# Moving one expert-weight split behind the decays, copying the convolution's halo columns to SBUF, and running the last tile's taps in token halves

### What does this kernel compute?

```python
xz = einsum('bld,ed->ble', x, W_in);  x_inner, z = split(xz, 2)          # 192 channels each
x_conv = silu(depthwise_conv3(x_inner) + conv_b)                         # pad 1, along the tokens
dt = softplus(x_conv @ dt_w.T + dt_b)
A_exp = exp(A * dt)
y = cumsum(x_conv * dt * A_exp, axis=tokens) * A_exp + x_conv * Dp
x1 = layernorm(x + (y * silu(z)) @ W_out.T)
scores = softmax(x1 @ gate_w.T)                                          # 8 experts, best two kept
routed = sum_k weight_k * ((silu(x1 @ w1_k + b1_k) * (x1 @ w3_k + b3_k)) @ w2_k + b2_k)
shared = (silu(x1 @ sw1 + sb1) * (x1 @ sw3 + sb3)) @ sw2 + sb2
out = layernorm(x1 + routed + shared)
```

### What does the change do?

ScalarE's split of the second group of expert weights moves from behind the first softplus to behind the three decays. ScalarE copies the four halo columns from PSUM to SBUF; the taps at the edges read the copy, and the step projection that overwrites the halo's bank waits for the copy and no longer for the last tap. The taps and the silu of AO run in two token halves: first half W0, first half W2, second half W0, second half W2, edge column; ScalarE's silu of the first half waits for the second of these, that of the second half for the last.

```diff
+        halo_sb = sb("halo_sb", [P, 4])
...
-                pe.wait_ge(convolved, 10)
+                pe.wait_ge(halo_copied, 1)
                 step_from(psDC, DT_CC, C, start=True)
-                pe.wait_ge(silu_done, 3)
+                pe.wait_ge(silu_done, 4)
                 steps_to_c()
...
+            def copy_halo():
+                act.wait_ge(halo_projected, 1)
+                act.activation(halo_sb[:], ps_halo, ACT.Copy).then_inc(halo_copied, 1)
...
+            def silu_conv_own(i):
+                at = slice(i * HALF, (i + 1) * HALF)
+                act.wait_ge(convolved, 9 if i == 0 else 12)
+                act.activation(xconv[:, AO, at], conv[:, AO, at], ACT.Silu).then_inc(silu_done, 1)
...
             middle_tap(C)
+            copy_halo()
             silu_conv(AF)
...
-            silu_conv(AO)
+            silu_conv_own(0)
+            silu_conv_own(1)
             act.preload_act_table_set("softplus")
             softplus(AF)
-            high_w13(1)
             softplus(C)
             softplus(AO)
             act.preload_act_table_set("natural_log_exp_and_others")
             decay(C)
             decay(AF)
             decay(AO)
+            high_w13(1)
             high_w13(2)
...
-                dve.wait_ge(halo_projected, 1)
+                dve.wait_ge(halo_copied, 1)
                 dve.wait_ge(convolved, 1)
-                tap(AF, slice(T - 1, T), ps_halo[:, 2:3], W2)
+                tap(AF, slice(T - 1, T), halo_sb[:, 2:3], W2)
...
-                tap(C, slice(0, 1), ps_halo[:, 0:1], W0)
-                tap(C, slice(T - 1, T), ps_halo[:, 1:2], W2)
+                tap(C, slice(0, 1), halo_sb[:, 0:1], W0)
+                tap(C, slice(T - 1, T), halo_sb[:, 1:2], W2)
...
                 dve.wait_ge(middle_done, 3)
-                tap(AO, slice(0, T), psum_A[:, T - 1:2 * T - 1], W0)
+                tap(AO, slice(0, HALF), psum_A[:, T - 1:T + HALF - 1], W0)
                 dve.wait_ge(convolved, 8)
-                tap(AO, slice(0, T - 1), psum_A[:, T + 1:2 * T], W2)
-                tap(AO, slice(T - 1, T), ps_halo[:, 3:4], W2)
+                tap(AO, slice(0, HALF), psum_A[:, T + 1:T + HALF + 1], W2)
+                tap(AO, slice(HALF, T), psum_A[:, T + HALF - 1:2 * T - 1], W0)
+                dve.wait_ge(convolved, 10)
+                tap(AO, slice(HALF, T - 1), psum_A[:, T + HALF + 1:2 * T], W2)
+                tap(AO, slice(T - 1, T), halo_sb[:, 3:4], W2)
...
-                dve.wait_ge(silu_done, u + 1)
+                dve.wait_ge(silu_done, 4 if u == AO else u + 1)
```

More of the change, by code:

```diff
@@ L163, in build @@
         halo_projected, projected, z_projected = sem("halo_projected"), sem("projected"), sem("z_projected")
+        halo_copied = sem("halo_copied")
         middle_done, convolved, silu_done = sem("middle_done"), sem("convolved"), sem("silu_done")
@@ L480, in middle_tap @@
                                bias=const(u, CB)).then_inc(middle_done, 1)
-            convolved_at = (3, 7, 10)
+            def copy_halo():
+                act.wait_ge(halo_projected, 1)
+                act.activation(halo_sb[:], ps_halo, ACT.Copy).then_inc(halo_copied, 1)
+            convolved_at = (3, 7)
             def silu_conv(u):
```

### Where does the old version spend its time?

One profiled execution on the slowest core, in us unless ns is written; L12 is line 12 of the kernel. 1 busy time (PEld: TensorE's weight loads), 2 busy tenths in 40 slices (PEclk: granted clock), 3 DMA queues, 4 the chain that ended last, 5 costly groups with the idle time before them and its releaser, 6 DMA issues.

```text
span 57.2 us, 919 instructions; the slowest of 8 cores (56.1 to 57.2 us)
## 1 busy us (share of the span) xinstructions
PE 51.2 (90%) x308; PEld 41.0 (72%) x308; DVE 40.7 (71%) x103; ACT 33.5 (59%) x56; POOL 23.7 (42%) x34
## 2 busy tenths in 40 slices
PE   2999999999999999999999999999999999996000
PEld 2994364354499999999969788887889989992000
DVE  3000469999267499996988898576899699928940
ACT  4400366979999995003348979627993767930600
POOL 6898000790000499999940000002955566200000
PEclk9999999999999999999999999999999999999975
DMA  0599989883000000000000000000000000000033
GB/s 0 122 297 207 222 261 278 289 298 117 0 0 0 11 0 0 0 0 6 0 0 0 0 0 0 0 0 0 11 0 0 0 6 0 0 0 0 0 91 93
DMA packets 1988, 3.30 MB, mean 58 GB/s; under 512 B 192, under 2 KB 1216, under 8 KB 1984
## 3 DMA queue, kind: packets, MB, share of 16 engines
q1 hardware_dynamic: 1984, 3.25, 19.8%
HBM read 2.99 MB, written 0.26 MB: 57 GB/s over the span
## 4 chain that ended last, share of the span: by engine, by line
PE 88%; DVE 5%; issue 1%; DVEq 1%
PE psC L236 10%; PE psD L236 10%; PE psD L268 5%; PE psD L231 5%; PE psD L229 5%; PE psD L230 5%; PE psA L239 5%; PE psZA L316 4%; PE psA L316 3%; PE psC L249 2%; PE psC L229 2%; PE psC L230 2%; PE psC L231 2%; PE psD L275 2%; PE psD L285 2%; DVE o_tm L830 2%
## 5 line engine op out<-in xcount | busy, mean ns | idle before, releaser
L967 POOL TENSOR_TENSOR h_l<-conv,h_h 128x512 fp32r<-128x512 f32 x2 | 2.6, 1300 | 10.4 <-ACT h_h L556 10.4
L236 PE MATMUL psD<-idle 128*128 128x128 f32 x32 | 5.7, 353 | 1.1 <-DVE idle L616 1.1
L236 PE MATMUL psC<-idle 128*128 128x128 f32 x50 | 6.3, 276 | 0.0
L236 PEld LDWEIGHTS psD<-idle 128*128 128x128 f32 x32 | 5.4, 261 | 1.1 <-DVE idle L616 1.1
L549 ACT ACTIVATE s_act<-psD,lead 128x512 f32<-128x512 f32 x8 | 5.4, 687 | 1.0 <-PE psD L231 0.5
L236 PEld LDWEIGHTS psC<-idle 128*128 128x128 f32 x50 | 5.9, 192 | 0.0
L933 POOL TENSOR_TENSOR decayed_z<-ae,sz 128x512 f32<-128x512 f32 x2 | 2.5, 1276 | 6.3 <-ACT ae L498 6.3
L479 ACT ACTIVATE conv<-psA,lead 128x512 f32<-128x512 f32 x2 | 1.5, 770 | 4.6 <-PE psA L239 4.6
L623 DVE SCALAR_TENSOR_TENSOR conv<-psA,lead,conv 128x511 f32<-128x511 f32 (+1 forms) x4 | 3.0, 747 | 1.2 <-ACT conv L479 1.1
L526 ACT ACTIVATE log_var<-mv,eps 128x2 f32<-128x2 f32 x2 | 0.6, 296 | 5.3 <-DVE mv L716 5.3
L835 DVE CAST pick_r<-pick 128x1024 fp32r<-128x1024 f32 x1 | 0.7, 694 | 4.2 <-POOL pick L925 4.2
(11 more groups left out here) (210 smaller groups left out, 158.6 us busy)
## 6 DMA issues: line engine op xcount, KB each, us to landing
w_raw<-w_dram SPq DMA_DIRECT2D x3, 384.0 KB, 9.4
w_raw<-w_dram SPq DMA_DIRECT2D x1, 576.0 KB, 8.9
lead<-lead_dram SPq DMA_DIRECT2D x1, 352.0 KB, 3.5
lead<-lead_dram SPq DMA_DIRECT2D x1, 288.5 KB, 4.2
out_dram<-o_tm SPq DMA_DIRECT2D x2, 128.0 KB, 1.8
wdt_sb<-w_dt_dram SPq DMA_DIRECT2D x1, 224.0 KB, 5.0
wout_gate<-w_out_gate_dram SPq DMA_DIRECT2D x1, 132.0 KB, 6.2
wz_sb<-w_z_dram SPq DMA_DIRECT2D x1, 128.0 KB, 4.0
```

What stands on the lines that cost most here:

```text
L236: pe.matmul(dst[:, 0:P], idle[:], idle[:], start=True, stop=True)
L967: pool.tensor_tensor(h_l[:, k], h[k], h_h[:, k].bitcast(F32), ALU.subtract).then_inc(hidden_low[k], 1)
```

### What were the times without the change?

| | before |
|---|---|
| median of 3 runs | 59.12 us |
| the profiled execution | 58.93 us, span 57.2 us on the slowest core |
| spans of the 8 cores | 56.1 to 57.2 us |
| busy: TensorE, VectorE, ScalarE, GpSimd | 51.2, 40.7, 33.5, 23.7 us |
| chain that ended last | TensorE 88% of the span, VectorE 5% |

### What was expected?

It saw ScalarE and VectorE's chain beside TensorE's own full queue, with ScalarE counting only where TensorE waits. Gains of 0.05 to 0.1 and 0.22 us, about 0.3 us together, gave 58.85 us, range 58.45 to 59.25.

### Did it help?

Change in run time: +0.82%.

The changed kernel took 59.48 us (median of 12 runs) against 59.08 us for the kernel before beside it: ratio 1.0082, 95% interval 1.0054 to 1.011. The ratios here go by fast runs alone and need not be the quotient of the two medians. It is slower by some 0.4 us, where 58.85 us had been forecast; the time lies above the forecast range.

The account below looks back on a forecast made before the run.

Parts of the forecast that it names:

- The step that failed: Halo columns before the edge taps: an early ScalarE copy fits into idle time; no cost was counted for it.
- TensorE's earlier product: TensorE's product into the halo's bank: its 0.33 us wait for the last tap mostly eaten at the fold copy, 0.05 to 0.1 left.
- The way to slower that was named: Four half-width taps at 0.7 us each: first softplus, fold copy and TensorE's full queue slip about 0.5 us, to 59.4 us.
- The later silu and softplus: Last tile: taps end some 0.35 us later, half the 0.63 us silu remains behind them, first softplus about 0.15 us later.
- The decays: ScalarE, with the 0.83 us weight split moved behind them: last softplus and decays about 0.55 us earlier.
- What reaches the end: End of the kernel: little of the earlier work arrives; the sum is about 0.3 us.
- the second output half gains: TensorE's weight load for the second output half: starts at about 25.76 instead of 25.98, so 0.22 us come back.
- The first half was to gain nothing: First output half: TensorE is full with 4.10 us of idle products until it starts; VectorE's earlier sums do not help.

### Why was the prediction wrong?

Two stretches of time serve as measures here, both from VectorE's first tap of the last tile: to the fold copy (VectorE's copy of the folded gate columns, on which TensorE's output work hangs) and to the weight load of the first transpose of x1, behind which all kernels take some 28.5 us.

**The main cause.** With the edge taps reading the halo from an SBUF copy, both tensor inputs of each tap lie in SBUF, and in these traces such a tap, where it met a running cast or subtraction of GpSimd, was held until that had ended. The last tile's edge tap, one column of 0.21 us, took 0.90 to 1.82 us on seven of eight cores, and everything up to the output projection hangs on it. With the halo copy taken out again, and the two other parts of the change kept, the kernel took 59.05 us against 59.09 before; with the copy alone added to the kernel before it took 59.90 against 59.02; and with all of the change kept, but GpSimd's cast and subtraction held until the edge taps were past, 58.99 against 59.09.

The Trainium skill says the same of these two engines ("SBUF — State Buffer", section "Who interferes with whom"; DVE is VectorE): "A DVE instruction with two SBUF inputs contends with a GpSimd instruction that reads SBUF". The traces agree: 1.82 us with two SBUF inputs beside the subtraction, 0.21 us with one in PSUM.

**The step that failed.** The prediction took the halo copy as free: it counted ScalarE's copy (which does fit into idle time: 0.17 us at 7.86) and TensorE's earlier product, and let the edge taps keep their 0.2 us from the new place. Missing from the sum was the term of the new source, up to 1.6 us for the tap. The profile before held a sign of it. The two skip products (xconv times sz, for the term x_conv * Dp), which read both tensors from SBUF, took 1.53 us on the core where they came behind GpSimd's subtraction and 2.96 us on core 4, where they ran beside it. The edge tap with its PSUM source kept 0.21 us in the middle of the subtraction on core 7:

```profile
11.17 1.82 POOL L939 TENSOR_TENSOR w_l<-w_raw,w_h 128x768 fp32r<-128x768 f32 x1
...
12.38 0.21 DVE L623 SCALAR_TENSOR_TENSOR conv<-psD,lead,conv 128x1 f32<-128x1 f32 x1
```

and on core 4:

```profile
11.70 2.96 DVE L704 SCALAR_TENSOR_TENSOR skip<-xconv,lead,sz 128x512 f32<-128x512 f32 x2
...
11.89 2.22 POOL L939 TENSOR_TENSOR w_l<-w_raw,w_h 128x768 fp32r<-128x768 f32 x1
```

There it cost nothing: VectorE's next work had room, and the fold copy came at 5.22 us on core 4 as on the slowest core. The change put the same wait on an instruction that the silu, the softplus and TensorE wait for.

**The way to slower that was named.** Half-width taps at nearly the cost of whole ones were given as the way to 59.4 us. The time came out near that, but not for that reason: four halves took 1.91 us, 0.48 each, just as estimated.

**The later silu and softplus.** The taps were forecast to end 0.35 us later (four at the estimated 0.48 make 0.40) and the first softplus 0.15 us. On core 3 of the changed kernel, whose edge tap was not held, the last tap ended 2.04 us after the tile's first, against 1.65 before: 0.39 us. The second silu ended at 2.49 us, against 2.32 for the whole silu before: 0.17 us. The decays start 7.10 us after the first tap in place of 7.52: 0.42 us earlier, where 0.55 was forecast.

**What reaches the end.** That the second output half gains was right, and its size too: 0.22 us forecast, and with the moved split alone its load came 1.60 us behind the first in place of 1.81. The first half was to gain nothing from VectorE's earlier work, but gained 0.07 us with the moved split alone: its first products, those of the skip, start 7.29 us after the first tap in place of 7.36. The copy of the folded output weights that they need stands in VectorE's queue among the weighings, and comes at 6.50 us in place of 6.87.

The prediction also counted 0.05 to 0.1 us from TensorE's product into the halo's bank, which it took to have waited 0.33 us for the last tap. No gain came from there: the 0.33 us were idle time of the weight load, not a wait that the copy could take away. In the kernel before, the trace puts the load's idle time down to the last tap, but the products themselves run on without a pause before the first of this pair:

```profile
12.80 1.12 PE L268 MATMUL psD<-xconv,wdt_sb 128*128 128x512 f32 x2
```

On all cores of the changed kernel the same load waits for no tap, and still has 0.33 us of idle time before it; its product starts 1.06 us behind the first product of tile C, as before. What the copy does remove is a wait that the halves bring in: with halves and the halo in PSUM this product starts 1.28 to 1.29 us behind, and the fold copy at 5.44 us in place of 5.22. That the forecast gain of 0.3 us comes near the 0.27 us measured where nothing collides (below) is therefore in part luck: one of its terms had another source.

**The balance.** The moved split alone makes the stretch from the last tile's first tap to the first transpose 0.27 us shorter (17.75 to 17.48 us). With the halves as well, and the halo in PSUM, it is 17.70: 0.22 us are given back. The halo copy takes that loss away where nothing collides: with the edge tap added first of the five, four cores had all three parts of the change and a stretch of 17.47 to 17.48 us. Where the edge tap is not held, but the skip products meet the subtraction and end 4.9 us after the first tap, the fold copy is late again (5.44 us) and the stretch is 17.66: so on core 3 of the changed kernel, and on all cores with GpSimd's two operations held. Where the edge tap is held it is 18.03 to 18.96 us, so that on these seven cores the copy costs 0.33 to 1.26 us against the halo in PSUM. Of all the kernels measured, the one with the moved split alone is the only one whose interval lies wholly on the faster side (58.83 against 59.02 us, ratio 0.994 to 0.9996).

### What carries over to other kernels?

Before a small operand is moved from PSUM to SBUF, see what else the reading VectorE instruction takes from SBUF and what GpSimd runs at that time: an operand in PSUM can be what keeps the two engines apart. When an instruction's source changes, its duration is a new term of the sum, however few columns it has. Idle time before a weight load is not yet a wait that can be removed: look whether the products paused. And when several cores wait for their own transfers, the place of a collision differs from core to core, and the slowest core sets the time, so look at all cores before an instruction is moved out of the way.

### What did the hardware show that was not expected?

- The hold does not go by size: a tap of 128x1 took 1.82 us, with its end 0.02 us behind the end of GpSimd's 1.80 us subtraction, and it stands in the profile as busy time with no idle time before it, so the table of waits names only its followers (ScalarE's silu, 1.87 us).
- It goes by turns: when VectorE's skip product came first, GpSimd's subtraction took 2.17 to 2.33 us in place of 1.81, and the second skip product then waited for the subtraction (2.96 us for the two in place of 1.40). Holding GpSimd back from one instruction can so move the collision to the next.
- A cast of GpSimd holds such a tap too: the two edge taps of tile C took 0.84 us beside it in place of 0.35.
- The per-channel scalar of the taps, which also lies in SBUF, does not count: taps with one tensor input in PSUM, one in SBUF and this scalar kept 0.21 us in the middle of the subtraction.
